# Expert feed-forward: up products of float32 data as three products of rounded parts, in a new order within a pair of tiles, and a reordered drain ahead of it

## The diff under test

The up weights are split once into a rounded part and a rest: ScalarE rounds them, expert by expert, between its work of the drain, and VectorE makes the rests in 16 half pieces. The transposed rows of a tile are split in the same way. An up product then is three F32R products (rounded rows with rounded weights, rounded rows with the weights' rest, the rows' rest with rounded weights). Down products stay float32. A pair's order becomes: up of tile 0, down of the previous pair's tile 1, hidden transposes of tile 0, row transposes of the next tile 0, up of tile 1, down of tile 0, hidden transposes of tile 1, row transposes of the next tile 1. There are 19 pairs and one single tile, as before.

In the drain the rest of the last sequence's stage D input is made at the end of the turn before; stage D's hidden evictions and its out products come ahead of the scaled rows of stage C. VectorE's sort no longer waits for the stored rows (GpSimd does, ahead of its first gather); the one-hot rows are made by 32 operations against a 16-bit index row in place of 4 against a float32 one, and the numbering is made in two halves. Memory is laid out anew to hold the parts.

```diff
+DRAIN_PLAN = [("lengths", "C", 0), ("out", "D", 0), ("out", "D", 1), ("out", "D", 2), ("rows", "C", 0), ("out", "D", 3)]
+DRAIN_PLAN += [("out", "D", 4), ("distances", "C", 0), ("expert", "C", 0), ("out", "D", 5)]
+
+
+def plan_of(turn):
+    return DRAIN_PLAN if turn.first == B + 2 else PLAN
...
+    up_hi = sbuf(under_phase1, "up_hi", [P, E, C, 2 * EH], F32R)
...
+    up_low = sbuf(under_up, "up_low", [P, E, C, 2 * EH], F32R)
...
+    H_BANK = (6, 1)
+    assert TILES_MAX == 2 * PAIRS + 1
+
+    def x_bank(u):
+        return bank[0][:, u * C * P:(u + 1) * C * P]
+
+    def down_bank(u):
+        return bank[7][:, u * D:(u + 1) * D]
...
-                sp.dma_start(up[:, e], w_view(d["L0_ffn_up_w"][e])).then_inc(s_wmoe, 16)
+                sp.dma_start(up[:, e], w_view(d["L0_ffn_up_w"][e])).then_inc(s_up[e], 16)
...
+        def round_up_weights(which):
+
+            for e in which:
+                act.wait_ge(s_up[e], 16)
+                copy(flat(up_hi[:, e]), flat(up[:, e])).then_inc(s_up_hi, 1)
...
+                after(act, "x1_kept", B - 1)
+                round_up_weights(range(2))
...
+                round_up_weights(range(2, 4))
+                scaled_rows()
...
+                        after(act, "c_nx", c)
+                        round_up_weights(range(4, 5))
...
+                round_up_weights(range(5, E - 1))
+                taken(act, it, "D.out")
+                round_up_weights(range(E - 1, E))
...
-        nc.scalar.activation(number[:, :, 1], in_tile[:], ACT.Copy, scale=io_p[:, 0:1]).then_inc(s_numbered, 1)
+        for half in range(2):
+            part = slice(half * NT // 2, (half + 1) * NT // 2)
+            nc.scalar.activation(number[:, part, 1], in_tile[:, part], ACT.Copy, scale=io_p[:, 0:1]
+                                 ).then_inc(s_numbered[half], 1)
 
         def transposed(k, u):
             after_tile(act, "m_x", k, u)
-            copy(m_xT[:, u].rearrange("p c s -> p (c s)"), bank[u][:, 0:C * P]).then_inc(mig[u]["m_xT"], 1)
+            copy(flat(m_xhi[:, u]), x_bank(u)).then_inc(mig[u]["m_xT"], 1)
 
         def step(k, n, nxt, nxt2):
-            for u in range(n):
-                after_tile(act, "m_up", k, u)
-                nc.scalar.activation(m_sg[:, u], bank[3 + 2 * u][:], ACT.Silu).then_inc(mig[u]["m_silu"], 1)
-                after_tile(act, "m_ht", k, u)
-                copy(m_hT[:, u].rearrange("p j s -> p (j s)"), bank[H_BANK[u]][:]).then_inc(mig[u]["m_hT"], 1)
-            for u in range(nxt):
-                transposed(k + 1, u)
+            for u in range(2):
+                if u < n:
+                    after_tile(act, "m_up", k, u)
+                    nc.scalar.activation(m_sg[:, u], bank[3 + 2 * u][:], ACT.Silu).then_inc(mig[u]["m_silu"], 1)
+                    after_tile(act, "m_ht", k, u)
+                    copy(m_hT[:, u].rearrange("p j s -> p (j s)"), bank[H_BANK[u]][:]).then_inc(mig[u]["m_hT"], 1)
+                if u < nxt:
+                    transposed(k + 1, u)
...
-        phase1_over(pool)
...
-        pool.tensor_tensor(number[:, :, 0], in_tile[:], io_n[:].unsqueeze(2).to_broadcast([P, NT, TILES_MAX]),
-                           ALU.mult).then_inc(s_numbered, 1)
+        for half in range(2):
+            part = slice(half * NT // 2, (half + 1) * NT // 2)
+            pool.tensor_tensor(number[:, part, 0], in_tile[:, part],
+                               io_n[:, part].unsqueeze(2).to_broadcast([P, NT // 2, TILES_MAX]),
+                               ALU.mult).then_inc(s_numbered[half], 1)
...
+        phase1_over(pool)
...
+        def store(k, u, n, more):
+
+            after_tile(pool, "m_out", k, u, n)
+            pool.indirect_dma_start(
+                out=d["out"], out_offset=bass.IndirectOffsetOnAxis(ap=m_token[:, u], axis=0),
+                in_=m_out[:, u], in_offset=None, bounds_check=B * S - 1, oob_is_err=False,
+            ).then_inc(mig[u]["m_stored"], 16)
+            if more:
+                gather(m_skip, rows_skip, m_row[:, 1, u], "m_skip", u)
+
+        def next_rows(k, u):
+            after_tile(pool, "m_x", k + 1, u)
+            after_tile(pool, "m_row", k, u)
+            gather(m_in, rows_x, m_row[:, 0, u], "m_loaded", u)
+
         def step(k, n, nxt, nxt2):
-            for u in range(nxt2):
-                after_tile(pool, "m_x", k + 1, u)
-                after_tile(pool, "m_row", k, u)
-                gather(m_in, rows_x, m_row[:, 0, u], "m_loaded", u)
-            for u in range(n):
-
-                after_tile(pool, "m_out", k, u)
-                pool.indirect_dma_start(
-                    out=d["out"], out_offset=bass.IndirectOffsetOnAxis(ap=m_token[:, u], axis=0),
-                    in_=m_out[:, u], in_offset=None, bounds_check=B * S - 1, oob_is_err=False,
-                ).then_inc(mig[u]["m_stored"], 16)
-                if u < nxt:
-                    gather(m_skip, rows_skip, m_row[:, 1, u], "m_skip", u)
+            if not isinstance(k, int) or k > 0:
+                store(k, 1, 0, n == 2)
+            if nxt2 > 0:
+                next_rows(k, 0)
+            store(k, 0, 1, nxt > 0)
+            if nxt2 > 1:
+                next_rows(k, 1)
...
+        def rest_of_up(halves):
+
+            for n in halves:
+                e, c_ = n // C, n % C
+                if c_ == 0:
+                    dve.wait_ge(s_up_hi, e + 1)
+                tt(up_low[:, e, c_], up[:, e, c_], up_hi[:, e, c_].bitcast(F32), ALU.subtract).then_inc(s_up_low, 1)
...
+            if it.first == B + 1:
+                rest(Turn(it.phase + 1, 0), "D.q", d_qT_low[:], d_qT_hi[:], "d_qhi")
...
-        phase1_over(dve)
-        dve.wait_ge(s_iota, 8)
+        after(dve, "c_expert", B - 1)
...
-            chain(tt(in_row[:, part], bc(r_place[:, 1, part], P), over(io_r[:], NT // QUARTERS, P), ALU.is_equal))
+            for n in range(part.start, part.stop):
+                ins = ts(in_row[:, n], io_r16[:], r_place[:, 1, n:n + 1], None, ALU.is_equal)
+            chain(ins)
...
+        rest_of_up(range(15, 16))
+
+        def rest_of_rows(k, u):
+            after_tile(dve, "m_xT", k, u)
+            tt(flat(m_xlow[:, u]), x_bank(u), flat(m_xhi[:, u]).bitcast(F32), ALU.subtract
+               ).then_inc(mig[u]["m_xl"], 1)
+
+        for u in range(2):
+            rest_of_rows(0, u)
...
+            hidden_tile(k, 0)
+            if nxt2 > 0:
+                next_row(k, 0)
+            if not isinstance(k, int) or k > 0:
+                sum_out(k, 1, 1, n == 2)
+            if nxt > 0:
+                rest_of_rows(k + 1, 0)
+            if n == 2:
+                hidden_tile(k, 1)
+            if nxt2 > 1:
+                next_row(k, 1)
+            sum_out(k, 0, 0, nxt > 0)
+            if nxt > 1:
+                rest_of_rows(k + 1, 1)
...
-        pe.wait_ge(s_wmoe, 16 * 2 * E)
+        pe.wait_ge(s_wmoe, 16 * E)
+        pe.wait_ge(s_up_low, C * E)
 
         def transpose_in(k, u):
             after_tile(pe, "m_loaded", k, u)
-            after_tile(pe, "m_xT", k, u, 0)
+            after_tile(pe, "m_xl", k, 1 - u, u)
             for c in range(C):
-                ins = nc.tensor.transpose(bank[u][:, c * P:(c + 1) * P], m_in[:, u, c * P:(c + 1) * P], ident[:])
+                ins = nc.tensor.transpose(x_bank(u)[:, c * P:(c + 1) * P], m_in[:, u, c * P:(c + 1) * P], ident[:])
             ins.then_inc(mig[u]["m_x"], 1)
 
         transpose_in(0, 0)
         transpose_in(0, 1)
 
         def step(k, n, nxt, nxt2):
-            expert = []
-            for u in range(n):
-                i = 2 * k + u
+            expert = {}
+
+            def choose(u, i):
                 at = tile_expert[0:1, i:i + 1] if isinstance(i, int) else tile_expert[0:1, bass.ds(i, 1)]
-                expert.append(pe.value_load(at, min_val=0, max_val=E - 1))
-
-            def up_half(u, half):
-                for c in range(C):
-                    w = up[:, bass.ds(expert[u], 1), c, half * EH:(half + 1) * EH]
-                    ins = product(bank[2 + 2 * u + half][:], m_xT[:, u, c], w.rearrange("p o n -> p (o n)"),
-                                  c == 0, c == C - 1)
+                expert[u] = pe.value_load(at, min_val=0, max_val=E - 1)
+
+            def up_half(u, half, x_low_new):
+                for x, w_part in ((m_xhi, up_hi), (m_xhi, up_low), (m_xlow, up_hi)):
+                    if x is m_xlow and x_low_new:
+                        after_tile(pe, "m_xl", k, u)
+                    for c in range(C):
+                        w = w_part[:, bass.ds(expert[u], 1), c, half * EH:(half + 1) * EH]
+                        ins = product(bank[2 + 2 * u + half][:], x[:, u, c], w.rearrange("p o n -> p (o n)"),
+                                      c == 0 and x is m_xhi and w_part is up_hi, c == C - 1 and x is m_xlow)
                 return ins
+
+            def up_tile(u):
+                after_tile(pe, "m_xT", k, u)
+                after_tile(pe, "m_h", k, u, 0)
```

(152 more changed lines are left out.)

33 lines of the change are left out of this document (5 added, 28 removed).

## What the kernel has to compute

```python
x = x + _L0_attn_ref(_layernorm(x), ...)                # self-attention, 16 heads, feed-forward 1024
x = x + _L0_xattn_ref(_layernorm(x), ctx_1024, ctx_1024, ...)   # cross-attention, 8 heads, feed-forward 1024
x = x + _L0_ffn_ref(_layernorm(x), ...)
# _L0_ffn_ref(x, scale, centroids, up_w, down_w):
    skip = x
    xn = _rms_norm(x, scale)
    ids = jnp.argmin(_dist2(xn, centroids), axis=-1)
    out = jnp.zeros_like(x)
    for e in range(8):
        h = jnp.einsum('bsd,dh->bsh', xn, up_w[e])       # 256 -> 1024
        a, g = jnp.split(h, 2, axis=-1)
        y = jnp.einsum('bsh,hd->bsd', a * jax.nn.silu(g), down_w[e])   # 512 -> 256
        out = jnp.where((ids == e)[..., None], y, out)
    return out + skip
```

## Where the time went without the edit

| | us |
|---|---|
| time, median of 3 | 1347.92 (1346.98 to 1354.15) |
| profiled execution: its time | 1350.49 |
| profiled execution: its span | 1348.8 |
| TensorE busy, whole span | 1223.9 (91%) |
| TensorE busy from 1000 to 1040 / 1040 to 1075 / 1075 to 1110 | 28.26 / 7.78 / 26.49 |
| TensorE busy from 1110 to the end (239 us) | 215.86 |
| granted TensorE clock in the same four stretches | 0.91 / 0.56 / 0.80 / 0.98 |

### Profiler output for the unedited kernel

The page is one execution under the profiler, slowest core; times in us unless marked ns, Lnnn a source line. Parts: engine busy times, 40 slices in busy tenths (PEclk is TensorE's granted clock), DMA queues, the critical chain, the costliest instruction groups (busy, mean ns, idle before and its releaser), DMA issues.

```text
span 1348.8 us, 29314 instructions
## 1 busy us (share of the span) xinstructions
PE 1223.9 (91%) x9542; PEld 915.5 (68%) x9543; DVE 811.2 (60%) x2110; ACT 611.4 (45%) x1288; POOL 413.7 (31%) x712
## 2 busy tenths in 40 slices
PE   6497999999999999999999999999985289999997
PEld 4274778778787877878787787878765145555554
DVE  3737667777786877778687777877644611211211
ACT  3426456464746646474654647465442122222211
POOL 1310324233142423314142331414122234444352
PEclk9598999999999999999999999999998589999998
DMA  8402520303213030321303032130383012121121
GB/s 265 126 1 110 222 107 17 111 16 109 80 52 117 16 109 16 109 80 48 121 16 109 16 109 77 48 124 9 111 324 113 16 49 64 51 62 53 55 66 28
DMA packets 51768, 112.29 MB, mean 83 GB/s; under 512 B 7333, under 2 KB 38863, under 8 KB 44944
## 3 DMA queue, kind: packets, MB, share of 16 engines
q1 hardware_dynamic: 45456, 96.81, 21.3%
q0 software_dynamic: 5616, 14.43, 3.6%
q10 hardware_dynamic: 656, 0.52, 0.1%
HBM read 89.72 MB, written 22.94 MB: 84 GB/s over the span
## 4 chain that ended last, share of the span: by engine, by line
PE 76%; DVE 10%; ACT 6%; issue 5%; DMA 2%; POOL 1%; SPq 0%; DVEq 0%; ACTq 0%; POOLq 0%
PE bank L1505 69%; PE bank L1540 3%; DVE a_p L1295 2%; PE bank L1706 2%; ACT shared L823 2%; PE bank L1869 1%; DMA rows_skip<-shared 1%; ACT shared L878 1%; ACT a_p L818 1%; DVE b_ql L1199 1%; DVE a_split L1227 1%; DVE a_split L1226 1%; DVE a_split L1225 1%; DVE a_ss L1236 1%; ACT a_sq L741 1%
## 5 line engine op out<-in xcount | busy, mean ns | idle before, releaser
L1505 PE MATMUL bank<-shared 128*128 128x256 f32 (+4 forms) x1730 | 320.3, 376 | 27.6 <-POOL shared L1030 11.3
L1505 PEld LDWEIGHTS bank<-shared 128*128 128x128 f32 (+2 forms) x1730 | 219.8, 166 | 88.7 <-issue 31.7
L1295 DVE TENSOR_TENSOR a_p<-a_p,eb 128x385 f32<-128x385 f32 x256 | 125.9, 555 | 75.6 <-ACT a_p L818 75.6
L1505 PE MATMUL bank<-up,shared 128*128 x312 | 143.8, 604 | 11.1 <-issue 11.1
L991 POOL TENSOR_SCALAR a_rz<-a_ms 128x2 f32<-128x2 f32 x16 | 3.1, 191 | 407.5 <-ACT a_sq L842 407.5
L818 ACT ACTIVATE a_p<-bank 128x385 f32<-128x385 f32 x256 | 105.1, 504 | 44.3 <-PE bank L1505 44.2
L1482 DVE TENSOR_TENSOR shared<-bank,shared 128x512 f32<-128x512 f32 x39 | 27.0, 692 | 153.7 <-ACT shared L876 153.7
L1505 PEld LDWEIGHTS bank<-up,shared 128*128 128x128 f32 x312 | 56.9, 192 | 75.6 <-issue 75.6
L876 ACT ACTIVATE shared<-bank 128x512 f32<-128x512 f32 x39 | 23.3, 597 | 137.2 <-PE bank L1505 137.2
L1505 PE MATMUL bank<-down,shared 128*128 x312 | 76.8, 390 | 7.2 <-ACT shared L878 7.2
L823 ACT ACTIVATE shared<-bank 128x512 f32<-128x512 f32 x128 | 66.1, 603 | 35.3 <-PE bank L1505 35.3
(11 more groups left out here) (237 smaller groups left out, 2724.8 us busy)
## 6 DMA issues: line engine op xcount, KB each, us to landing
w_low<-low_w SPq DMA_DIRECT2D x44, 1024.0 KB, 4.8
up<-in_L_ffn_up_w SPq DMA_DIRECT2D x8, 1024.0 KB, 13.9
x_in<-in_x SPq DMA_DIRECT2D x16, 256.0 KB, 2.7
shared<-in_ctx SPq DMA_DIRECT2D x16, 256.0 KB, 3.1
rows_x<-shared SPq DMA_DIRECT2D x16, 256.0 KB, 5.8
rows_skip<-shared SPq DMA_DIRECT2D x16, 256.0 KB, 6.2
down<-in_L_ffn_down_w SPq DMA_DIRECT2D x8, 512.0 KB, 12.3
toep<-a_hT SPq DMA_DIRECT2D x1, 3072.0 KB, 10.2
```

The costliest lines, as they stand in the source:

```text
L1295: tt(a_p[:, n_ % NPA], a_p[:, n_ % NPA], eb[:, n_], ALU.mult).then_inc(sig["a_p"], 1)
L1505: return mm(out, lhsT=lhsT, rhs=rhs, start=first, stop=last, **kw)
```

## On the chip

The edit saved 1.4% of the run time.

| | before | after |
|---|---|---|
| time, median of 4, us | 1347.45 (1346.82 to 1354.15) | 1330.59 (1329.67 to 1332.55) |
| ratio, with its 95% interval | | 0.9858 (0.984 to 0.9876) |
| span of the profiled execution | 1348.8 | 1328.4 |
| first up product of the expert tiles starts at | 1085.50 | 1090.08 |
| from there to the end | 263.3 | 238.3 |

The account below looks back on a forecast made before the run. TensorE was taken to set the pace in the expert tiles; 1348 less 36 for the products and 10 in the drain gave about 1302 us, with 1282 to 1322 holding it 8 times in 10.

Parts of the forecast that it names:

- term of the F32R products: Expert tiles: three F32R products take 0.64 us where a float32 product took 0.87; 0.23 us saved per product, 36 us in all.
- the order keeps the idle time within some tenths of a us per pair: Expert tiles: with a down or up before the waiting hidden transposes, TensorE's remaining idle time stays small; a pair about 11.2 us.
- the added work lies mostly in gaps: Drain: the eight roundings and sixteen rests added fall mostly in gaps of ScalarE and VectorE; no separate cost given.
- gain of the early out products: Drain: the last sequence's out products come earlier, its second norm still waits for stores behind weight loads; 5 us gained.
- sort's term: Drain's sort: VectorE no longer waits out the last store (2.49 us) and one-hot rows get shorter; another 5 us gained.
- strongest way to the other side: Expert tiles: issue holds every F32R product to 0.40 us, adding 2.6 us per pair, near 1389 us; chance of slower 0.06.

## Review

### Why the forecast had the direction right and the size wrong

The kernel became faster because the three F32R products of an up product take less of TensorE than one float32 product: 0.169 us less, measured by putting float32 products back into the changed kernel (a pair of tiles took 13.31 us against 11.96, all expert tiles 264.7 against 238.3). Over 156 products that is 26 us. The rest of the change took 6 to 7 us of this back: with float32 products put back the kernel was 0.44% slower than before (6 us), most of it by a longer drain. The forecast had 46 us of gain, 36 by the products and 10 in the drain; the measured gain is 17 us by the medians, 19 by the ratio. Of the miss of 29 us, by the traces, 16 are the drain, 10 the products and 1.4 the order of a pair.

- **The term of the F32R products was too large.** The forecast had 0.23 us per product, 36 us in all. It took a float32 product at 0.87 us, from twelve records in 5.41 us (six products, which would be 0.90), and an F32R product of 512 columns at 0.214, twice the difference of two mean durations (388 and 281 ns). Starts are what counts: float32 records start every 0.429 us (0.858 for a product), and F32R products every 0.231 us. The trace of the kernel before had it: its F32R products of 256 columns start every 0.118 us, where the forecast worked out 0.107. This is 10 us of the miss.
- **The step "the order keeps the idle time within some tenths of a us per pair" looked at the wrong wait.** It counted on a down or up product between each up product and the transposes that wait for its evictions (ScalarE and VectorE taking its results out of their bank). That part came true: in the middle of a pair TensorE no longer waits for an eviction, as it did for 0.33 us. But TensorE's idle time at the head of a pair, where the next pair's first up product starts, went from 0.60 us to 1.39, and the profile shows nothing but issue ahead of it. In the sum it is small: with float32 products put back a pair took 13.29 us in the mean where the old order took 13.11, and all expert tiles took 264.7 us in place of 263.3. What the forecast missed is larger, that this idle time, which it carried along as a constant, need not be there. The new order ends a pair with six short transposes, while the sequencer has the loop's branch, two reads of expert numbers and addresses to do. Moving only the loop's boundary to behind the down products, with TensorE's instructions in the same order, took the head's idle time to zero, a pair to 10.30 us and the kernel to 1303 us, 27 less. The eight down records ahead of the boundary, 1.7 us of work, can't be the whole reason: the old order had them too and still idled for 0.60. In the moved variant six transposes, which need no expert's number, stand between the boundary and the first up product; that they cover the rest is argued, not shown. The Trainium skill, "Perfetto Trace Analysis", section "Sequencer Loop", says that a sequencer pushes engine instructions into a queue, while it starts executing a control instruction in microcode. The trace agrees: the read of an expert number in the middle of a pair, behind down products, leaves no idle time.
- **The forecast's step "the added work lies mostly in gaps" failed, and this is the largest part of the miss.** It counted 10 us of gain in the drain; measured from the last sum of the second attention to the first up product, the drain went from 71.2 to 77.2 us. With the rests of the up weights left out it took 69.1 and the kernel 8 us less. VectorE's gap was not free, since GpSimd worked in it on what VectorE waited for: beside the rests, GpSimd's small operations of the last norms took 1.10 us in place of 0.22, and the last norm, whose steps alternate between the two engines, took 12.25 us from its first sum to its scaled rows in place of 9.30; without the rests it took 9.30. The Trainium skill, "SBUF — State Buffer", section "Who interferes with whom", says that a VectorE instruction with two inputs in SBUF contends with a GpSimd instruction that reads SBUF. The trace agrees: a rest has two such inputs, and the 1.10 us are close to the 1.19 us that a lone rest takes. Another 3 of the 6 us are not in every execution: the same drain took 74.2 us where the loop's boundary was moved, and what differed is told next.
- **The gain of the early out products is not to be seen.** The hidden products do start earlier, by 3.8 us against that last sum (6.2 us after it in place of 10.1). But the out products of stage D were split around the rows of stage C, where TensorE stood for 4.26 us, and in the profiled execution it then ran at a granted clock of 0.56: 28 records took 9.54 us, where the same code in another execution, after a stop of 3.16 us, took 5.38 at 1.00. With the rests left out and all eight out products ahead of the rows, the drain took 67.4 us, 1.7 less than without the rests alone, but at a higher granted clock, so that the gain isn't shown to be theirs. The forecast took 5 us there, and no more, since the last sequence's second norm would wait for stores behind the weight loads; in the trace no instruction of that norm waits for a store.
- **The sort's term was half right.** VectorE no longer waits 2.2 us for the stores, as forecast. But the one-hot rows did not get shorter: 32 operations take 7.69 us, four took 6.97. The longest quarter of the work, beside GpSimd's numbering, took 3.41 us in place of 3.20, and each of the others 1.40 in place of 1.24.
- **The strongest way to the other side did not come.** It was that issuing products with a register address would hold each F32R product to 0.40 us; they start every 0.231 us.

The sum by these parts, -26 from products, +1.4 from the order and +6 from the drain, is -19; the spans of the two traces differ by 20.4 us, and the rest is that the drain began 1.5 us sooner in the second. What of the 1.39 us at a pair's head is branch, reads and addresses was not taken apart by a run. The trace has a hint: it is 0.68 us into the second pair, which is outside the loop and reads its expert numbers at constant places, 1.13 into the first turn of the loop, and 1.37 to 1.42 in the later turns.

### What to carry to other kernels

Look for the place of a loop's boundary where work that needs no register is queued on the engine that sets the pace, ahead of it and right behind it; here the place was worth 27 us, as much as the faster products in the loop. Price a faster instruction by the distance of starts, not by durations. Before adding work to an idle stretch of VectorE, look in the timeline at whose operations lie beside it: here a chain that alternated with GpSimd ran in that stretch, and both engines lost time.

### What the runs showed of the hardware

- A GpSimd operation on 128 x 2 elements took 0.22 us alone and 1.10 beside a VectorE subtraction of two 128 x 1024 tiles; the first gather, beside such a subtraction, took 2.08 us, and 1.25 both in the kernel before and with the rests left out.
- At a granted clock of 1.00, F32R products started every 0.118 us with 256 columns and every 0.231 with 512, records of float32 every 0.215 and 0.429.
- A pair's head behind six short transposes left TensorE idle for 1.39 us with the loop's boundary there, and for nothing with the boundary ahead of those transposes and behind eight down records.
- The same drain met granted clocks of 0.56, 0.61 and 1.00 in three executions, after TensorE had stood for 4.26, 3.32 and 3.16 us; 28 records took 9.54, 8.72 and 5.38 us.
